# A four-layer graph network on one core: peaks on GpSimd, later weights as steps of element 0, a 65-column low part, another order

## The edit

The first block prepares only the adjacency and the weights of layer 0. The other fifteen weight units become steps of element 0: high part on ScalarE (`w_hi`), low part on GpSimd (`w_lo`) or VectorE (`s_lo`), score columns on VectorE (`score`), with a table `ONCE`; their loads are issued at the head of the second block. The two operations that make the negated peak of each graph softmax go from VectorE to GpSimd, as one subtraction and two one-column operations. The sum column of V moves to the front, and the low part of the probabilities multiplies only 65 of the 97 columns. `AT` is another table throughout; `PERIOD` stays. In the sorted lists, ScalarE does `w_hi` 0 to 7 ahead of the first `rows`, and VectorE does `s_lo` 0 to 2 and `score` 0 and 1 ahead of the first `stats`; `score` 1 waits for all eleven later vectors.

```diff
-    VC = 3 * DH + 1
+    VC, VLOW = 3 * DH + 1, 2 * DH + 1
...
-            return v3[:, :, :, k * DH:(k + 1) * DH]
+            return v3[:, :, :, 1 + k * DH:1 + (k + 1) * DH]
...
+                            width = VLOW if part else VC
-                            last = pe.matmul(ps[:, at0:at0 + VC], pT16[h % 2][:, part, kc, blk(c)],
-                                             v3[:, kc, h, :], start=(n == 0), stop=(n == 2 * C - 1))
+                            last = pe.matmul(ps[:, at0:at0 + width], pT16[h % 2][:, part, kc, blk(c)],
+                                             v3[:, kc, h, 0:width], start=(n == 0), stop=(n == 2 * C - 1))
...
-                def top_logit(g, u):
-                    dve.wait_ge(tmin_done(g), head(g, u))
...
-                    mark(dve.tensor_tensor(zz[g][:], dmin[g][:], source_cols(g), ALU.subtract), ("zz", g))
-
-                def negated_peak(g, u):
-                    after(("zz", g))
-                    dve.scalar_tensor_tensor(out=npeak[g][:], in0=zz[g][:], scalar=SLOPE[g], in1=zz[g][:],
-                                             op0=ALU.mult, op1=ALU.min).then_inc(peak_ready(g), 1)
...
+                def negated_peak(g, u):
+                    pool.wait_ge(tmin_done(g), head(g, u))
...
+                    made(pool.tensor_tensor(zz[g][:], dmin[g][:], source_cols(g), ALU.subtract))
+                    for c in range(C):
+                        last = pool.tensor_scalar(npeak[g][:, c:c + 1], zz[g][:, c:c + 1], SLOPE[g], zz[g][:, c:c + 1],
+                                                  ALU.mult, ALU.min)
+                    last.then_inc(peak_ready(g), 1)
...
+                def low_of_plain(k, _):
+                    n = plain_units[k]
+                    _, dst, _, stage = units[n]
+                    pool.wait_ge(split_hi, FIRST_UNITS + n + 1)
+                    pool.tensor_tensor(dst[:, 1], stage, f(dst[:, 0]), ALU.subtract).then_inc(plain_lo, 1)
...
+                def high_of_unit(n, _):
+                    _, dst, _, stage = units[n]
+                    act.wait_ge(staged[group_of(n)], 16 * group_size(group_of(n)))
+                    act.activation(dst[:, 0, :, 0:D], stage, ACT.Copy).then_inc(split_hi, 1)
...
+                def score_columns(g, _):
...
+                    if g:
+                        dve.wait_ge(vectors_in, 16 * VECTORS)
...
-        AT = dict(
-            load=(0, 0.000), stats=(0, 12.159, 83.491, 107.843, 181.589, 284.147),
...
+        AT = dict(
+            load=(0, 1146.512), stats=(0, 1202.317, 1244.814, 1263.672, 1338.486, 1446.887),
...
+        ONCE = dict(
+            s_lo=(0, 542.441, 1098.970, 1143.871, 1276.147, 1278.875),
+            w_hi=(0, 595.178, 793.651, 891.441, 920.022, 1054.000, 1138.038, 1140.032, 1196.283, 1278.136, 1281.047, 1298.644, 1312.401, 1332.888, 1334.346, 1334.579),
+            score=(0, 1157.552, 1165.234, 1224.128, 1280.753, 1283.573), bv=(0, 1274.752), bo=(0, 1334.029),
+            w_lo=(0, 1447.295, 1460.160, 1468.049, 1492.757, 1493.298, 1501.041, 1506.241, 1519.169, 1547.969, 1548.580),)
```

More of the change, by code:

```diff
@@ L184, in adj_preln_kernel @@
         loaded = [sem(f"loaded{k}") for k in range(XI)]
[L188 to L191, removed]
         def halves(w, k):
             return w[k * D:(k + 1) * D, :].rearrange("(c p) n -> p c n", p=P)
[L197 to L211, removed]
         def bcast(v):
@@ L217, in column, with as_f32 @@
             return v.rearrange("(c p) -> p c", p=P)
[L219 to L226, removed]
+        def as_f32(t):
+            return t.bitcast(F32).rearrange("p t c n -> p (t c n)").rearrange("p (k n) -> p k n", k=2)
@@ new lines, in adj_preln_kernel, with head_unit, out_unit @@
+        adj_i, adjt_i, adj_f, adjt_f, linked = (t[:] for t in (tb1, ea1, xs[0], cx, rb5))
+        first_units = [(halves(L0_W_t, k), w0[:, :, C * k:C * k + C, :], xs[2 + k][:]) for k in range(2)]
+        products = rb5
+        def head_unit(h):
+            return halves(W_heads[h], 0), wh[:, :, C * h:C * h + C, :], 1 + h, (ea3 + tb3)[h][:]
+        def out_unit(h):
+            return (halves(W_out, h), wout[:, :, C * h:C * h + C, :], None,
+                    (rb[:], fu[:], eao[:], tbc[:, 0:2, :])[h])
@@ new lines, in adj_preln_kernel @@
+        GROUPS = (1, 4, 7, 11, 15)
+        plain_units = [n for n, unit in enumerate(units) if unit[2] is None]
+        scored_units = [n for n, unit in enumerate(units) if unit[2] is not None]
+        W_Q, W_K, W_V, W_O, W_OUT, W_F1, W_F2 = 1, 2, 3, 4, 5, 9, 10
+        avecs = [(L1_a_src, L1_a_dst)] + [(a_heads[h, 0:D], a_heads[h, D:2 * D]) for h in range(HG)]
+        avec = [xs[1][:], as_f32(pT16[0]), as_f32(pT16[1]), xs[2][:], xs[3][:]]
+        staged = [sem(f"staged{k}") for k in range(len(GROUPS))]
@@ L227, in adj_preln_kernel @@
+        first_in, vectors_in, small, adj_in = sem("first_in"), sem("vectors_in"), sem("small"), sem("adj_in")
+        bv_out, bo_made = sem("bv_out"), sem("bo_made")
+        split_hi, plain_lo, scored = sem("split_hi"), sem("plain_lo"), sem("scored")
+        FIRST_UNITS, FIRST_VECTORS, VECTORS, SMALL = 2, 3, 11, 7
+        vstep, vsteps = sem("vstep"), [0]
         pool_step, POOLED = sem("pool_step"), 4
         wcol = sb("wcol", [P, HG + 1, C, 2])
-        def all_staged(n):
-            return 32 if n | 1 < NU else 16
+        reached = sb("reached", [P, C])
@@ L234, in adj_preln_kernel, with group_of, group_size, load_unit @@
+        def group_of(n):
+            return sum(n >= last for last in GROUPS)
+        def group_size(k):
+            return GROUPS[k] - (GROUPS[k - 1] if k else 0)
+        def load_unit(sp, n):
+            sp.dma_start(units[n][3], units[n][0]).then_inc(staged[group_of(n)], 16)
+        def load_vectors(sp, g, signal):
+            for k in range(2):
+                sp.dma_start(avec[g][:, k, :], bcast(avecs[g][k])).then_inc(signal, 16)
         with nc.Block() as block:
@@ L236, in _ @@
             def _(sp):
[L237 to L245, removed]
                 sp.dma_start(adj_i.bitcast(I32), adj.rearrange("(c p) n -> p c n", p=P)).then_inc(adj_in, 16)
                 sp.dma_start(adjt_i.bitcast(I32), adj_t.rearrange("(c p) n -> p c n", p=P)).then_inc(adj_in, 16)
[L249 to L261, removed]
+                for src, _, stage in first_units:
+                    sp.dma_start(stage, src).then_inc(first_in, 16)
+                sp.dma_start(xin[0][:], x[0].rearrange("(c p) d -> p c d", p=P)).then_inc(loaded[0], 16)
+                sp.dma_start(degb[:, 0, :], bcast(L0_b)).then_inc(first_in, 16)
+                load_unit(sp, 0)
+                load_vectors(sp, 0, first_in)
+                for u in range(1, XI):
+                    sp.dma_start(xin[u][:], x[u].rearrange("(c p) d -> p c d", p=P)).then_inc(loaded[u], 16)
+                for n in range(1, 4):
+                    load_unit(sp, n)
                 for dst, v in ((bq_c, bq), (bk_c, bk), (bv_c, bv), (b1_c, b1)):
@@ L264, in _ @@
                         sp.dma_start(dst[:], column(v)).then_inc(small, 16)
[L265 to L269, removed]
+                load_vectors(sp, 1, vectors_in)
                 for u in range(XI):
@@ L280, in _ @@
                                    pattern=[[-1, P]], channel_multiplier=1).then_inc(pool_step, 1)
[L282 to L286, removed]
+                for n, (_, dst, stage) in enumerate(first_units):
+                    pool.wait_ge(split_hi, n + 1)
+                    pool.tensor_tensor(dst[:, 1], stage, f(dst[:, 0]), ALU.subtract).then_inc(plain_lo, 1)
             @block.scalar
             def _(act):
[L291 to L303, removed]
+                act.wait_ge(first_in, 16 * (FIRST_UNITS + FIRST_VECTORS))
+                for _, dst, stage in first_units:
+                    act.activation(dst[:, 0], stage, ACT.Copy).then_inc(split_hi, 1)
             @block.vector
@@ L322, in _ @@
                 chain(dve.tensor_reduce(out=has[:], in_=linked, axis=AX.X, op=ALU.max))
[L324 to L327, removed]
+                chain(dve.reciprocal(reached[:], has[:]))
+                chain(dve.tensor_tensor(reached[:], reached[:], has[:], ALU.mult))
+                dve.wait_ge(first_in, 16 * (FIRST_UNITS + FIRST_VECTORS))
@@ L328, in _ @@
                 for c in reversed(range(C)):
                     chain(dve.tensor_scalar(degb[:, c, :], degb[:, 0, :], deg[:, c:c + 1], None, ALU.mult))
[L330 to L354, removed]
@@ L363, in _ @@
-                dve.wait_ge(bv_out, 1)
-                chain(dve.tensor_tensor(bo_nan[:, 0, :], bo_nan[:, 0, :], ps[:, 0:D], ALU.add))
-                for c in reversed(range(C)):
-                    chain(dve.tensor_scalar(bo_nan[:, c, :], bo_nan[:, 0, :], zz[0][:, c:c + 1], None, ALU.mult))
         PERIOD = 55.940
-        SHIFTED = {0: -0.076, 1: -0.048, 2: -0.056, 3: -0.032, 4: -0.017, 27: 0.013, 28: 0.043, 29: 0.048, 30: 0.059, 31: 0.096}
```

(122 more changed lines are left out.)

101 lines of the change are left out of this document (50 added, 51 removed).

## What the kernel has to compute

```python
# x: [32, 256, 256], adj: [256, 256]; every layer is x = x + layer(relu(layernorm(x)))
L0: deg * (h @ Wi.T + b) + adj @ (h @ Wj.T)
L1: Wh = h @ W                       # attention by added scores, one head
    e = leaky(Wh @ a_src [:, None] + Wh @ a_dst [None, :], 0.2)
    out = softmax(where(adj, e, -inf)) @ Wh
L2: q, k, v = h @ Wq.T + bq, ...     # 8 heads of 32
    out = softmax(where(adj, q @ k.T / sqrt(32), -inf)) @ v @ Wo.T + bo
L3: 4 heads of 256 as in L1 (leaky 0.01), each through elu, joined by W_out:
    one more such attention, elu, then layernorm(relu(out @ w1 + b1) @ w2 + b2 + out)
```

## The kernel as it stood

| | |
|---|---|
| median of 3 runs | 1843.33 us (1838.1 to 1846.28) |
| the profiled execution | 1847.85 us, its span 1846.0 us |
| TensorE busy | 1684.7 us (91%) |
| VectorE busy | 1621.6 us (88%) |
| ScalarE busy | 1535.8 us (83%) |
| GpSimd busy | 868.2 us (47%) |
| DMA traffic | 127.71 MB |
| mean granted TensorE clock | 0.978 of full speed |

### One profiled run, no edit

One profiled execution on the slowest core, in us unless ns is written; L12 is line 12 of the kernel. 1 busy time (PEld: TensorE's weight loads), 2 busy tenths in 40 slices (PEclk: granted clock), 3 DMA queues, 4 the chain that ended last, 5 costly groups with the idle time before them and its releaser, 6 DMA issues. The chain is left out here.

```text
span 1846.0 us, 44959 instructions
## 1 busy us (share of the span) xinstructions
PE 1684.7 (91%) x14856; PEld 1628.5 (88%) x14856; DVE 1621.6 (88%) x5359; ACT 1535.8 (83%) x3634; POOL 868.2 (47%) x1492
## 2 busy tenths in 40 slices
PE   0577999999999999999999999999999999999984
PEld 0467999999999999999999999999999999999884
DVE  6357899999999999999999999999999999999863
ACT  2247888889998888899988889999888899998873
POOL 4113455545444555554445555544455555444443
PEclk9778999999999999999999999999999999999997
DMA  5011222211222222112222221122222211212200
GB/s 168 32 60 53 75 82 81 81 57 59 67 63 81 82 81 78 53 63 63 70 82 81 81 72 61 59 64 71 81 81 81 76 62 59 66 58 76 76 18 12
DMA packets 101863, 127.71 MB, mean 69 GB/s; under 512 B 16640, under 2 KB 89344, under 8 KB 101632
## 3 DMA queue, kind: packets, MB, share of 16 engines
q1 hardware_dynamic: 101632, 124.85, 21.4%
HBM read 82.71 MB, written 42.07 MB: 68 GB/s over the span
## 5 line engine op out<-in xcount | busy, mean ns | idle before, releaser
L588 POOL TENSOR_SCALAR ea<-ea,rs 128x256 f32<-128x256 f32 x256 | 134.5, 537 | 477.1 <-DVE rs L1204 472.6
L764 ACT ACTIVATE pb<-lg,hmin 128x256 f32<-128x256 f32 x512 | 231.4, 516 | 68.3 <-DVE hmin L1250 68.1
L1250 DVE CUSTOM_DVE_ANT_0 lg<-ps,maskp 128x256 f32<-128x256 f32 x512 | 191.0, 415 | 34.0 <-PE ps L1001 33.5
L811 PE MATMUL ps<-pT,whs 128*128 128x256 f32 x1536 | 212.7, 288 | 6.6 <-DVE fu L1220 4.4
L811 PE MATMUL ps<-wh,hT 128*128 128x256 f32 x1536 | 211.8, 288 | 0.9 <-DVE cols L1147 0.9
L811 PE MATMUL ps<-wout,hid 128*128 128x256 f32 x1536 | 212.4, 288 | 0.1
L811 PEld LDWEIGHTS ps<-pT,whs 128*128 128x128 f32 x1536 | 191.6, 190 | 15.0 <-issue 7.1
L811 PEld LDWEIGHTS ps<-wh,hT 128*128 128x128 f32 x1536 | 194.5, 193 | 1.3 <-DVE cols L1147 1.3
L811 PEld LDWEIGHTS ps<-wout,hid 128*128 128x128 f32 x1536 | 192.6, 192 | 0.4 <-POOL hid L608 0.4
L1258 DVE TENSOR_TENSOR pT<-ps,pT 128x512 f16<-128x512 f32 x256 | 171.8, 683 | 14.2 <-ACT pT L772 13.0
L608 POOL TENSOR_TENSOR hid<-fu,hid 128x512 fp32r<-128x512 f32 x128 | 172.6, 1349 | 21.4 <-ACT hid L778 17.9
(11 more groups left out here) (190 smaller groups left out, 4771.3 us busy)
## 6 DMA issues: line engine op xcount, KB each, us to landing
stacks<-qk_dram SPq DMA_DIRECT2D x768, 64.0 KB, 2.0
qk_dram<-hT SPq DMA_DIRECT2D x32, 512.0 KB, 2.6
qk_dram<-wp SPq DMA_DIRECT2D x32, 512.0 KB, 2.6
tbc<-t_dram SPq DMA_DIRECT2D x32, 512.0 KB, 3.9
xin<-x_in SPq DMA_DIRECT2D x32, 256.0 KB, 4.2
out<-xs SPq DMA_DIRECT2D x32, 256.0 KB, 2.3
t_dram<-st_rows SPq DMA_DIRECT2D x128, 1.0 KB
xs<-a_heads SPq DMA_DIRECT2D x4, 128.0 KB, 6.2
```

The lines of the kernel that those rows point to most:

```text
L588: last = pool.tensor_scalar(ea(g)[:, c, :], ea(g)[:, c, :], rs[g][:, c:c + 1], 1.0, ALU.mult, ALU.mult)
L764: last = act.activation(pb[h % 2][:, c, :], lg[h % 2][:, c, :], ACT.Exp, bias=hmin[h % 2][:, c:c + 1], scale=-1.0)
L811: last = pe.matmul(dst, lhs(a, t), rhs(b, t), start=(not low and opens and n == 1), stop=(low is not False and closes and n == terms * len ...
L1250: last = dve.tensor_tensor_reduce(out=lg[h % 2][:, c, :], in0=bank(head_bank(h))[:, c, :], in1=maskp[:, c, :], scale=-SCALE, scalar=3.0e38 ...
```

## Forecast, written ahead of the run

The prediction took TensorE to bound the steady stretch, busy 388.94 of 400 us. It summed 1843 - 9 (waits) - 5 (matmuls) - 6 (start) + 2 (peaks on GpSimd) = 1825 us, range 1795 to 1855.

## Measured

Faster: a run takes 2.3% less time than it did.

The kernel after takes 1801.57 us (median of 4 runs, 1798.31 to 1802.58), the kernel before 1843.78 us beside it: a ratio of 0.9772, 95% interval 0.9746 to 0.9798. That is 42 us less; 18 us less had been forecast. The profiled execution of after has a span of 1800.3 us.

The account below looks back on a forecast made before the run.

Parts of the forecast that it names:

- the peaks' longer time on GpSimd and its slowing of VectorE: Graph softmax: a peak takes some 0.45 us longer on GpSimd, whose work slows VectorE; 2 us taken back.
- The narrower matmuls: Low half of P times V, 65 columns for 97: at most 18 us by columns alone, 5 us taken.
- The reason supposed for the loss: In P times V, the unchanged load of the weights may hide most of the at most 18 us; 5 us taken.
- The start: Preparation of weights before the first statistics, at 43.40 us before: the start moves earlier by about 6 us only.
- The two scorings ahead of the first statistics: VectorE's list at the start: statistics still stand behind them, the second waiting for every vector; start moves about 6 us.
- The waits of TensorE: Steady stretch: two small operations per softmax leave VectorE, which often ends these waits; a fifth of 42 us, 9 us.
- The bound: Steady stretch: about 11 us in 400 of waiting, some 42 us over 1,520, unless TensorE's own work shrinks.
- The relief of VectorE: Each softmax: two small operations off VectorE, 24.5 and 39.0 us busy time, 2.0 us per element; 9 us less waiting.

## Afterwards

### Why the prediction had the direction and less than half of the size

The change made the kernel 42 us faster (1843.78 to 1801.57 us); 18 us had been forecast, as 9 us of shorter waits of TensorE, 5 us of narrower matmuls, 6 us of an earlier start, less 2 us for the peaks' longer time on GpSimd and its slowing of VectorE.

**The narrower matmuls (5 us forecast): about right.** With the low part back at 97 columns alone the kernel took 1804.99 us, so they give some 3 us, little more than the runs differ among themselves. The reason supposed for the loss, that the load of the weights hides most, was wrong: sixteen matmuls went from 0.87 to 0.76 us, by 14 ns for each of the eight narrowed ones, which would be 14 us in all. That the size came out near is luck. A part of the loss is shown by the chain of waits: about 15 of the 52 us of an element do not run through TensorE, by which share an estimate of 4 of the 14 us is lost. The rest is open.

**The start (6 us forecast): about right.** With the old first block alone put back the kernel took 1809.06 us, so it gives 7.5 us. The two scorings ahead of the first statistics still held it, as was read from the lists: the statistics began at 33.98 us for 43.40, 9.4 us earlier where 6 us had been forecast.

**The waits of TensorE (9 us, less 2 us): the step that failed, in its size and in its reason.** A fifth of TensorE's waiting, 9 us, was to go because VectorE had two small operations less for each softmax; 2 us were to come back because GpSimd has more to do and slows VectorE. Taking the other two parts off, 31 us came from the peaks on GpSimd and the new order together. The bound, that at most some 42 us of waiting could be won, held. The relief of VectorE is not the reason: with no peaks on any engine and the old order the kernel still took 1835.62 us, 8 us less; and with two idle operations of the same size given back to VectorE in the new order it took 1806.65 us, 5 us more.

Nor does either part do it alone. The peaks on GpSimd in the old order took 1846.12 us; GpSimd's list, which waits in order for each masked minimum (the smallest masked score of a row, formed on VectorE), became the chain there for 13 us of an element. The new order with the peaks on VectorE took 1856.95 us, and 1849.07 us at later places.

The main cause is that VectorE no longer collides with GpSimd at the masked minimum, because a peak on GpSimd makes GpSimd wait there: this wait is worth 25 us. The trace of before has VectorE's operations with two SBUF inputs stretched beside GpSimd's long ones: the masked minimum took 547 ns in the mean, and 419 ns after the change; the product with gamma of the last normalisation 948 and 483 ns. The new order moved the product away; in every run with that order it took 482 or 483 ns. What this alone is worth was not measured.

For the minimum the way to the time is in the trace: once per element of the kernel before it was stretched to some 1.5 us beside an addition on GpSimd, the low part of the probabilities (`pT`) came late behind it, and TensorE waited 0.79 us for that, its greatest wait (17.4 us in 1,200). After the change this wait is gone. The minimum was freed by the wait that a peak on GpSimd brings with it: GpSimd can't start its next long addition before the minimum is done. Three runs in the new order show it: without any peaks 1814.63 us (minimum 507 ns in the steady stretch); with only the wait, and no peaks, 1789.45 us (418 ns); with wait and peaks 1801.57 us (420 ns). So the wait is worth 25 us, and the peaks themselves, with the exponentials waiting for them, cost 12 us of it. Here too the way to the time is in the traces: the next low part of weighted rows (`whs`) stands behind the minimum in VectorE's list, and TensorE's wait for it fell with the wait of GpSimd from 1.23 to 0.52 us per element, 0.71 of the 0.76 us by which an element became shorter.

What was seen and put on the wrong side: the prediction had the row of a scoring operation that took 1.39 us beside GpSimd and another of 0.43 us without, and counted the collision only as a cost, since GpSimd gets more work. It did not ask at which moments GpSimd would fall silent, nor look for other rows of before in which one shape of instruction had two durations.

One way to add up the 31 us goes by the runs without peaks: leaving them out of the old order gives 8 us; going on to the new order takes 1835.62 to 1814.63 us, which less the 10.9 us of columns and start is an estimate of 10 us for the order; the wait gives 25 us; the peaks on GpSimd take 12 back. Open is how much of it belongs to the order in another sequence of steps. The parts don't simply add, for the same wait in the old order (inside the run with the peaks moved alone) freed the minimum as well (424 ns) and won nothing. TensorE's wait for `pT` went there too, from 17.4 us in 1,200 to none, but 9.2 us came for the normalisation behind GpSimd's list, and an element took 52.79 us as before (52.72); what took the rest of the gain was not settled. With the peaks on VectorE in the new order GpSimd doesn't wait, and the same collision comes back: the minimum took 462 ns in the mean and the subtraction of the last softmax 947 ns, and TensorE's waits for the two steps behind them grew by 1.66 us per element, of 1.69 us by which an element became longer. How much of that is the collision and how much the two operations standing there was not separated.

### What to carry to other kernels

Where VectorE and GpSimd both work on SBUF, look in the trace for instructions of one shape whose times differ (0.42 and 1.52 us here), and for what the other engine ran at that moment; such a collision on the chain can be removed by order or by a wait on GpSimd, which may pay even where nothing needs it (25 us here, in the new order; the wait that the moved peaks brought into the old order won nothing). Work moved to an idle engine joins a list that runs in order: ask what stands behind it there, and what it will wait for. When a change moves work and refits the order, the parts may not add up; here neither won anything alone, and the two runs that do one part each show that at once.

### What the runs showed that had not been expected

- A kernel with less work was slower: leaving the peaks out of the kernel after took it from 1801.57 to 1814.63 us, since GpSimd ran its addition beside the masked minimum.
- Sixteen fp16 x bf16 matmuls with a new 128x128 weight load each take 0.86 or 0.87 us at 97 columns and 0.76 us with eight of them at 65: 12 to 14 ns each for 32 columns, with the loads unchanged.
- With the peaks on VectorE in the new order, a subtraction on 128x2 elements took 0.98 us beside a GpSimd operation and 0.16 us at other places; both its inputs lie in SBUF, and its size does not tell its time while GpSimd is at work.
